# A decoder layer on eight cores: value weighing in one piece of four key tiles per chunk, and the experts' picks first in their step

## The chip, the cores and the metric

One Trainium2 chip, eight cores, each with its own two of the sixteen sequences; the cores do not talk to each other. The metric is device time in microseconds of the slowest core.

## What is computed

x has shape (16, 512, 512), the context (16, 120, 512). Three residual steps, all in float32:

```python
x = x + self_attention(layernorm(x))     # 16 heads of 32, relative position bias
x = x + cross_attention(ctx, ctx, layernorm(x))   # exp feature maps, softmax, fc
x = x + expert_ffn(layernorm(x))
```

Self-attention per head: `softmax(q k^T / sqrt(32) + bias) v`, where the bias comes from a table by the distance of query and key. Cross attention maps values, keys and queries through a small matrix and takes exp(z) and exp(-z), weighs the 120 context rows with a softmax, and multiplies by `fc_w`. The expert layer works on groups of 32 tokens: `logits = x @ controller` (32 experts x 4 sets = 128 columns) plus a tiny tie-breaker; in each group and each column the token with the greatest logit is picked (`perm = logits == max`); the picked tokens go through the expert's two small layers, and the result is sent back to their places.

## The kernel before

Each core holds two sequences of 512 tokens: four token tiles of 128 each, four column blocks of 128 (four heads of 32 in a block). Three stages run one behind the other, each a block of five instruction streams, one per engine, that are ordered by semaphores alone. A stage begins when all engines have left the one before.

**Self-attention** (lines 28 to 776) works in eight chunks, a chunk being one column block of one sequence, that is four heads. A chunk has 16 steps, one for each head and query tile. The order of work is written out by hand. In step n TensorE issues the scores of step n + 2 (`scores`, L376, one 128x512 matmul into one of three banks), then the extra pieces that `pieces(n)` (L67) lists for this step, then the four transposes of the probabilities of step n - 5 (`turn_probs`, L387). VectorE adds the bias of step n and finds the greatest value (`add_bias`, L576, an operation and a short read of its accumulator), and copies every second transposed tile out of PSUM (`take_probs`, L517, of step n - 7). ScalarE takes the exponential of step n (`exponentiate`, L683) and copies the other transposed tiles, ahead of its exponential. `scores` waits until VectorE is through with the step that last used the bank, three steps back; `turn_probs` waits likewise for the copy of three tiles back.

The extra pieces, by r = the step within its chunk: query and key projections of the next chunk but one block in steps 0 to 7 (`Q_AT`, `K_AT`), turning the output of the chunk before last in step 0, and the weighing of the values of the chunk before (`weigh_values`, L398): four key tiles, for each four matmuls that fill one 32-column quarter of the array each (form 128*32) and accumulate into one shared bank. It is cut into two pieces of two key tiles, in steps 9 and 12, and in the last chunk and behind it in steps 9 and 11. When the last piece is done, ScalarE copies the result one step later (`take_output`, L691). The last chunk has the context's features in the place of projections; behind it a tail of steps turns the last probabilities, weighs the last values and makes the query features of cross attention (`turn_queries`, L450).

**Cross attention** (lines 779 to 1205) has 32 steps and a tail of 15. In the tail, the first sequence is normalised and turned for the expert stage, and in step 38 TensorE computes the controller's logits (`expert_logits`, L947) and, behind them, the output matmuls of the last token tile (`fully_connected`, L1001, 24 matmuls). In step 39 VectorE adds that output to the tokens (`add_output`, L1113), takes statistics of a tile (`statistics`, L1051) and, last in the step, makes the picks (`pick_tokens`, L1068): add the tie-breaker, greatest in each group, compare.

**The expert stage** (lines 1208 to 1649) starts with the picks: `turn_picks` (L1411) transposes them, and the tokens are dispatched.

Of the kernel before, what the change touches and what calls it, by code (L numbers as in the profile page):

```python
# [27 lines left out]
def self_attention(nc, x_in, x, w, ident_in, cross):  # L28
# [7 lines left out]
    T, C, G = L // P, D // P, P // DK  # L36
# [6 lines left out]

    Q_AT, K_AT, WEIGH_AT, WEIGH_LAST = (0, 1, 2, 3), (4, 5, 6, 7), (9, 12), (9, 11)
    V_FIRST = 2
    V_PARTS = ({4: (8, 11), 5: (11, 14), 6: (14, 16)},
               {6: (0, 1), 7: (1, 4), 8: (4, 7), 9: (7, 10), 10: (10, 13), 11: (13, 16)})
# [17 lines left out]
    def pieces(n):  # L67

        cc, r = divmod(n, PER)
        if n < 2 * B:  # L70

            half = C // 2 * (n % 2)
            yield ("qk"[n // 2 % 2], 1), range(half, half + C // 2)
        for b, parts in enumerate(V_PARTS):
            if n in parts:
                for p in range(*parts[n]):
                    yield ("v", b, p // C), range(p % C, p % C + 1)
        if 1 < cc < CHUNKS and r == 0:
            yield ("o", cc - 2), range(T)
        if n - LAST in CONTEXT_AT:  # L80
            yield ("cT", CONTEXT_AT.index(n - LAST)), range(C)
        for kind, at in (("kz", KEYS_AT), ("vz", VALUES_AT)):
            if n - LAST in at:
                yield (kind, *divmod(at.index(n - LAST), 2)), range(BY_BANK)
        for kind, at in (("q", Q_AT), ("k", K_AT)):
            if r in at and 0 < cc < CHUNKS - 1:
                k = at.index(r)
                yield (kind, cc + 1), range(k, k + 1)
        weigh_at = WEIGH_AT if cc < CHUNKS - 1 else WEIGH_LAST
        if r in weigh_at and 0 < cc <= CHUNKS:  # L90
            j = weigh_at.index(r)
            yield ("w", cc - 1), range(2 * j, 2 * j + 2)
        if n - LAST == TURN_AT:
            for k in range(C):
                yield ("cx", k), range(T)
        if n - LAST in LAST_OUTPUTS_AT:
            yield ("o", CHUNKS - 2 + LAST_OUTPUTS_AT.index(n - LAST)), range(T)
        if 0 <= n - LAST - QUERIES_AT < PAIRS:
            yield ("cz", n - LAST - QUERIES_AT), range(1)
# [679 lines left out]
def cross_attention(nc, x, w, cross, experts):  # L779
# [4 lines left out]
    P_, B, T, D = x.shape  # L784
# [18 lines left out]
    PICK_AT = LOGITS_AT + 1  # L803
# [34 lines left out]
    with ExitStack() as ctx:  # L838
# [35 lines left out]
        def freed(eng, i):  # L874

            eng.wait_ge(m_free[i % SHARED], i // SHARED + 1)

        def filled(eng, use):
            eng.wait_ge(m_full, use_of[use] + 1)
            return ps_m[use_of[use] % SHARED], m_free[use_of[use] % SHARED]  # L880
# [156 lines left out]
        def on_vector(n):  # L1037
            return n % 2 == 0 or n < VECTOR_TAKES
# [10 lines left out]
        @block.vector  # L1049
        def _(dve):  # L1050
            def statistics(t):  # L1051

                dve.wait_ge(fc_free, t + 1)
                if t >= T:
                    nc.vector.bn_stats(experts.stats[:, t - T, :], x[:, 1, t - T, :]).then_inc(s_stats, 1)
                    return
                nc.vector.bn_stats(stats[:, t, :], x[:, 0, t, :]).then_inc(s_stats, 1)
                if t == T - 1:
                    dve.wait_ge(s_stats, T)
                    for i in range(T):  # L1060
                        nc.vector.bn_aggr(mv[:, i, :], stats[:, i, :]).then_inc(s_mv, 1)

            def normalise(t):
                dve.wait_ge(s_rstd, 1)
                nc.vector.tensor_scalar(experts.xn[0][:, t, :], x[:, 0, t, :], mv[:, t, 0:1], rstd[:, t:t + 1],
                                        ALU.subtract, ALU.mult).then_inc(normed, 1)

            def pick_tokens():  # L1068

                bank, free = filled(dve, ("el",))  # L1070
                by_group = lambda ap: ap.rearrange("p (g t) -> p g t", t=TG)
                dve.wait_ge(ctrl_loaded, 64)
                nc.vector.tensor_tensor(by_group(logit[:]), by_group(bank[:]),
                                        tie[:].unsqueeze(1).to_broadcast([P, L // TG, TG]), ALU.add).then_inc(free, 1)
                freed(dve, use_of["el",])
                nc.vector.tensor_reduce(best[:], by_group(logit[:]), X, ALU.max).then_inc(best_ready, 1)
                dve.wait_ge(best_ready, 1)
                nc.vector.tensor_tensor(by_group(experts.pick[:, 0:L]), by_group(logit[:]),
                                        best[:].unsqueeze(2).to_broadcast([P, L // TG, TG]),
                                        ALU.is_equal).then_inc(picked, 1)  # L1080

            def greatest(n):

                slot = n % PROBS
                dve.wait_ge(s_full, n + 1)
                nc.vector.tensor_reduce(top[:, slot, :],
                                        ps_s[n % SCORE_BANKS][:, 0:G * S].rearrange("p (a s) -> p a s", s=S), X, ALU.max
                                        ).then_inc(top_ready, 1)
                dve.wait_ge(top_ready, n + 1)
                if n >= PROBS:  # L1090
                    dve.wait_ge(exp_done, G * (n - PROBS + 1))
                nc.vector.tensor_scalar(ntop[:, slot, :], top[:, slot, :], -SCALE, None, ALU.mult).then_inc(ntop_ready, 1)  # L1092

            def invert(n):
                dve.wait_ge(exp_done, G * (n + 1))
                if n >= PROBS:
                    dve.wait_ge(prob_ready, n - PROBS + 1)
                nc.vector.reciprocal(rtotal[:, n % PROBS, :], total[:, n % PROBS, :]).then_inc(rtotal_ready, 1)  # L1098

            def take_tokens(b, k):  # L1100
                bank, free = filled(dve, ("x", b, k))
                nc.vector.tensor_copy(xnT[b][:, k, :], bank[:]).then_inc(free, 1)

            def low_output(i):
                bank, free = filled(dve, ("w", i))
                dve.wait_ge(o_high, i + 1)
                half, u = i % 2, i // 2
                space = slice(half * BY_BANK, (half + 1) * BY_BANK)
                nc.vector.tensor_tensor(oT[:, u % 2, 1, space, :].rearrange("p r n -> p (r n)"), bank[:],  # L1109
                                        oT[:, u % 2, 0, space, :].bitcast(F32).rearrange("p r n -> p (r n)"),  # L1110
                                        ALU.subtract).then_inc(free, 1)

            def add_output(u):  # L1113
                dve.wait_ge(fc_full, u + 1)
                dve.wait_ge(x_biased, u + 1)
                b, t = divmod(u, T)
                nc.vector.tensor_tensor(x[:, b, t], x[:, b, t], ps_fc[:], ALU.add).then_inc(fc_free, 1)

            greatest(0)
            for n in range(STEPS + TAIL):  # L1120
                if n + 1 < STEPS:
                    greatest(n + 1)
                if n < STEPS:
                    invert(n)
                m = n - TURN_LAG - 1
                if 0 <= m < STEPS and on_vector(m):
                    take_probs(dve, nc.vector.tensor_copy, m)

                for use in pieces(n - 1):
                    if use[0] == "x":  # L1130
                        take_tokens(*use[1:])
                    elif use[0] == "w":
                        low_output(use[1])
                i = n - FC_AT - 1
                if 0 <= i < FC_PIECES:

                    dve.wait_ge(fc_high, i + 1)
                    some = slice(i * PAIRS // FC_PIECES, (i + 1) * PAIRS // FC_PIECES)
                    nc.vector.tensor_tensor(fc_split[:, 1, some], fc[:, some], fc_split[:, 0, some].bitcast(F32),
                                            ALU.subtract).then_inc(fc_low, 1)  # L1140
                for u, j, _ in fc_pieces(n - 1):
                    if j == FC_PIECES - 1:
                        add_output(u)
                for u, j, _ in fc_pieces(n - 2):
                    if j == FC_PIECES - 1 and u < TILES - 1:
                        statistics(u)
                if 0 <= n - NORM_AT < T:
                    normalise(n - NORM_AT)
                if n == PICK_AT:
                    pick_tokens()  # L1150

        @block.scalar
        def _(act):
# [637 lines left out]
```

## Time and profile before

| what | value |
|---|---|
| runs shown | 469.22 and 469.59 us, median 469.4 |
| profiled execution | 469.8 us |
| its span on the slowest core (core 1) | 468.0 us; the other cores 464.7 to 467.9 |
| TensorE busy | 431.7 us (92% of the span) |
| TensorE weight loads | 326.7 us |
| VectorE busy | 306.2 us (65%) |
| ScalarE busy | 305.8 us (65%) |
| GpSimd busy | 97.7 us (21%) |
| mean granted TensorE clock, core 1 | 0.978 of full |

The span runs from the first to the last instruction of the core; the time of the execution lies 1.8 us above it. Matmul ends are modelled, so distances between starts are safer than durations. One fp32 matmul shows as two records, so a piece of two key tiles for four heads (8 matmuls) has 16. In the rows, PE is TensorE, PEld its weight loads, DVE VectorE, ACT ScalarE, POOL GpSimd; L and a number is the line of the kernel; `x16` counts merged instructions; a bracket at the end gives the idle time of the engine before the row and what ended it. Self-attention fills the span to about 231 us, cross attention to 362 us, the expert stage the rest.

### The profile page before, as it was taken

To read this page: it belongs to the slowest core of one execution; us is meant where nothing else is said; L and a number is where in the kernel's file an instruction comes from. 1 tells how busy PE (TensorE), PEld (TensorE's weight loads), DVE (VectorE), ACT (ScalarE), POOL (GpSimd) and SP (SyncE) were. 2 spreads that over 40 slices of the span, in tenths; PEclk is the share of its full clock that TensorE was granted. 3 is DMA by queue.
4 is the path that set the end of the run, shared out by engine and by line. 5 is a ranking of instruction groups with operands and counts; after the bars stand their busy time and mean duration, and the time that the engine had idled before them with its cause. 6 is when DMAs were issued, how large, how long until landed. Compare 5 with 4: busy or idle time off the path is not lost. (4 is left out here: it accounts for less than half of the span.)

```text
span 468.0 us, 8898 instructions; the slowest of 8 cores (464.7 to 468.0 us)
## 1 busy us (share of the span) xinstructions
PE 431.7 (92%) x2980; PEld 326.7 (70%) x2980; DVE 306.2 (65%) x696; ACT 305.8 (65%) x882; POOL 97.7 (21%) x100
## 2 busy tenths in 40 slices
PE   7899999999999999997968899999896879999995
PEld 5688886867777686864454577777674646999962
DVE  4756488888888797685587456555522734444895
ACT  1544388888888888885597866666320546888750
POOL 2334000141031010102253433445200632000000
PEclk9989999999999999999989999999999899999998
DMA  7888615674868556200082850000000123868324
GB/s 193 240 202 217 141 39 136 167 187 116 177 158 190 126 134 133 49 1 1 13 216 73 244 151 31 2 2 0 2 1 0 30 83 90 217 188 237 80 79 148
DMA packets 41739, 52.63 MB, mean 112 GB/s; under 512 B 5743, under 2 KB 25327, under 8 KB 41695
## 3 DMA queue, kind: packets, MB, share of 16 engines
q1 hardware_dynamic: 39391, 49.96, 42.6%
q10 hardware_dynamic: 2304, 2.10, 1.3%
q8 instruction: 25, 0.41, 0.4%
q14 instruction: 19, 0.16, 0.1%
HBM read 33.17 MB, written 2.10 MB: 75 GB/s over the span
## 5 line engine op out<-in xcount | busy, mean ns | idle before, releaser
L688 ACT ACTIVATE sa_prob<-sa_prob,sa_top 128x512 f32<-128x512 f32 x128 | 91.8, 719 | 19.2 <-DVE sa_top L591 18.6
L591 DVE CUSTOM_DVE_ANT_0 sa_prob<-sa_ps_s,sa_bias 128x512 f32<-128x512 f32 x128 | 84.7, 686 | 18.4 <-PE sa_ps_s L384 13.2
L394 PEld LDWEIGHTS sa_ps_t<-shared_ident,sa_prob 128*128 128x128 f32 x512 | 61.8, 140 | 23.6 <-ACT sa_prob L688 7.6
L394 PE MATMUL sa_ps_t<-shared_ident,sa_prob 128*128 128x128 f32 x512 | 76.8, 274 | 0.7 <-ACT shared_y L529 0.7
L1170 ACT ACTIVATE ca_prob<-ca_ps_s,ca_ntop 128x120 f32<-128x120 f32 x128 | 44.4, 362 | 26.3 <-DVE ca_ntop L1092 25.9
L384 PE MATMUL sa_ps_s<-sa_stack 128*128 128x512 f32 x128 | 60.3, 473 | 0.0
L1012 PE MATMUL ca_ps_fc<-ca_fc_split,ca_oT 128*128 128x512 f32 x192 | 52.4, 412 | 0.0
L529 DVE COPY shared_y<-sa_ps_t 128x512 f32<-128x512 f32 x62 | 42.7, 689 | 14.1 <-PE sa_ps_t L394 13.9
L529 ACT COPY shared_y<-sa_ps_t 128x512 f32<-128x512 f32 x66 | 37.6, 576 | 16.1 <-PE sa_ps_t L394 15.3
L918 POOL TENSOR_TENSOR ca_prob<-ca_prob,ca_rtotal 128x480 f32<-128x480 f32 x32 | 31.6, 987 | 55.2 <-DVE ca_rtotal L1098 55.2
L340 PE MATMUL sa_ps_m<-early_xT_high,sa_w_parts 128*128 128x512 f32 x128 | 40.4, 397 | 0.3 <-DVE sa_xT_low L614 0.3
L1012 PEld LDWEIGHTS ca_ps_fc<-ca_fc_split,ca_oT 128*128 128x128 f32 x192 | 34.1, 189 | 9.1 <-issue 3.0
L1632 ACT ACTIVATE ff_inner<-ff_ps_f,shared_bias 32x32 f32<-32x32 f32 x128 | 35.7, 279 | 7.0 <-PE ff_ps_f L1449 5.5
L304 POOL TENSOR_TENSOR tokens<-tokens,sa_o 128x512 f32<-128x512 f32 x8 | 10.3, 1283 | 137.4 <-DVEq L608 137.4
L1109 DVE TENSOR_TENSOR ca_oT<-ca_ps_m,ca_oT 128x512 fp32r<-128x512 f32 x16 | 11.1, 692 | 39.9 <-ACT ca_oT L1182 39.9
L1571 DVE COPY shared_y<-ff_ps_d 128x256 f32<-128x256 f32 x32 | 19.1, 601 | 25.9 <-PE ff_ps_d L1464 25.9
L1464 PE MATMUL ff_ps_d<-late_f,ff_inner 128*128 128x128 f32 (+1 forms) x192 | 33.5, 311 | 0.4 <-issue 0.4
L411 PE MATMUL sa_ps_m<-shared_y,cross_xn 128*32 128x512 f32 x256 | 30.6, 598 | 1.1 <-ACT shared_y L529 1.1
L984 PE MATMUL ca_ps_t<-shared_ident,ca_prob 128*120 128x128 f32 x128 | 20.8, 287 | 7.5 <-DVE ca_probT L1046 6.5
L1170 ACT ACTIVATION_READ_ACCUMULATOR ca_prob<-ca_ps_s,ca_ntop 128x1 f32 x128 | 26.5, 207 | 0.0
L1449 PEld LDWEIGHTS ff_ps_f<-ff_wide,shared_y 128*128 128x128 f32 x192 | 24.8, 192 | 2.2 <-DVE ff_wide L1499 1.2
L340 PEld LDWEIGHTS sa_ps_m<-early_xT_high,sa_w_parts 128*128 128x128 f32 x128 | 23.8, 189 | 3.7 <-POOL sa_w_parts L285 0.5
(155 smaller groups left out, 784.8 us busy)
## 6 DMA issues: line engine op xcount, KB each, us to landing
sa_stack<-sa_split SPq DMA_DIRECT2D x128, 128.0 KB, 2.4
sa_bias<-in_skewed SPq DMA_DIRECT2D x16, 448.0 KB, 4.6
late_f<-in_f SPq DMA_DIRECT2D x48, 128.0 KB, 3.7
shared_y<-in_f SPq DMA_DIRECT2D x24, 256.0 KB, 4.7
late_f<-in_f SPq DMA_DIRECT2D x16, 256.0 KB, 6.6
ca_fc<-in_fc SPq DMA_DIRECT2D x4, 512.0 KB, 8.3
out<-tokens ACTq DMA_DIRECT2D x16, 128.0 KB, 1.9
tokens<-in_x SPq DMA_DIRECT2D x4, 256.0 KB, 3.8
```

Source lines behind the costliest of these rows:

```text
L340: mm = nc.tensor.matmul(ps_m[i % 2][:], w_parts[:, which, w_part, k, :], xT_parts[x_part][:, b, k, :], start=(k == 0 and term == 0), stop= ...
L384: nc.tensor.matmul(ps_s[n % 3][:], stack[:, hh % STACKS, 0, t * P:(t + 1) * P], stack[:, hh % STACKS, 1, :], start=True, stop=True).then_i ...
L394: tr = nc.tensor.transpose(ps_t[m % 3][:, t * P:(t + 1) * P], prob[:, h % PROBS, t, j * P:(j + 1) * P], ident[:])
L411: mm = nc.tensor.matmul(ps_m[i % 2][a * DK:(a + 1) * DK, :], v[:, b, j, f:f + DK], probT[:, (cc * G + a) % TURNED, j, :], start=(j == 0), ...
L529: copy(probT[:, h % TURNED, j, :], ps_t[m % 3][:]).then_inc(t_free[m % 3], 1)
L591: nc.vector.tensor_tensor_reduce(prob[:, hh % PROBS, t, :], ps_s[n % 3][:], bias[:, h % BIASES, off:off + L], -1.0, -LOWEST, ALU.add, ALU.min,
L688: nc.scalar.activation(tile, tile, ACT.Exp, bias=top[:, n % (2 * T):n % (2 * T) + 1], scale=-1.0, accum_out=total[:, cc, t, a:a + 1]).then ...
L918: nc.gpsimd.tensor_tensor(prob[:, n % PROBS], prob[:, n % PROBS], rtotal[:, n % PROBS].unsqueeze(2).to_broadcast([P, G, S]), ALU.mult).the ...
L1012: mm = nc.tensor.matmul(ps_fc[:], oT[:, u % 2, o_part, r, :], fc_split[:, fc_part, r, :], start=(r == 0 and i == 0), stop=(r == PAIRS - 1 ...
L1170: op = nc.scalar.activation(prob[:, slot, a, :], ps_s[n % SCORE_BANKS][:, a * S:(a + 1) * S], ACT.Exp, bias=ntop[:, slot, a:a + 1], scale= ...
L1464: mm = nc.tensor.matmul(out[:, columns], inner[:, q + i, :], f2_at(m)[:, columns], start=True, stop=True)
L1632: op = nc.scalar.activation(inner[mine, q, a * GROUPS:(a + 1) * GROUPS], ps_f[u % 3][mine, a * GROUPS:(a + 1) * GROUPS], ACT.Relu, bias=bi ...
```

## The change

Two edits. The weighing of a chunk's values is made in one piece of four key tiles, in step 10 of the next chunk, and in step 9 of the last chunk and of the tail. The picks of the experts are made at the head of VectorE's step 39 of cross attention, ahead of the last addition and the statistics, instead of behind them. No instruction and no transfer is added or taken away; ScalarE's copy of the weighed values moves with the piece, from step 13 to step 11, and in the last chunk from step 12 to step 10.

```diff
-    Q_AT, K_AT, WEIGH_AT, WEIGH_LAST = (0, 1, 2, 3), (4, 5, 6, 7), (9, 12), (9, 11)
+    Q_AT, K_AT, WEIGH_AT, WEIGH_LAST = (0, 1, 2, 3), (4, 5, 6, 7), (10,), (9,)
...
         weigh_at = WEIGH_AT if cc < CHUNKS - 1 else WEIGH_LAST
         if r in weigh_at and 0 < cc <= CHUNKS:
             j = weigh_at.index(r)
-            yield ("w", cc - 1), range(2 * j, 2 * j + 2)
+            yield ("w", cc - 1), range(T * j, T * j + T)
...
             greatest(0)
             for n in range(STEPS + TAIL):
+                if n == PICK_AT:
+                    pick_tokens()
                 if n + 1 < STEPS:
                     greatest(n + 1)
...
                 if 0 <= n - NORM_AT < T:
                     normalise(n - NORM_AT)
-                if n == PICK_AT:
-                    pick_tokens()
```

## Rows read from the trace of the kernel before

**Rows 1.** Busy time by stretch: us, engines with instruction counts, granted clock, DMA share, GB/s

```profile
90.00:120.00 30.00, 30.00 (x205) 21.42 (x207) 25.86 (x64) 25.82 (x64) 6.52 (x6) 1.00 0.68 166
```

**Rows 2.** TensorE in order of time around a second piece: start, us, instruction

```profile
98.48 0.48 PE L384 MATMUL sa_ps_s<-sa_stack 128*128 128x512 f32 x1
98.89 1.92 PE L411 MATMUL sa_ps_m<-shared_y,cross_xn 128*32 128x512 f32 x16
100.75 0.66 PE L394 MATMUL sa_ps_t<-shared_ident,sa_prob 128*128 128x128 f32 x4
101.16 0.48 PE L384 MATMUL sa_ps_s<-sa_stack 128*128 128x512 f32 x1
101.47 0.60 PE L394 MATMUL sa_ps_t<-shared_ident,sa_prob 128*128 128x128 f32 x4
101.83 0.48 PE L384 MATMUL sa_ps_s<-sa_stack 128*128 128x512 f32 x1
```

**Rows 3.** Weight loads inside the piece that starts at 94.87, in order of time

```profile
95.32 0.13 PEld L411 LDWEIGHTS sa_ps_m<-shared_y,cross_xn 128*32 128x32 f32 x4 [0.30 <-issue]
95.75 0.13 PEld L411 LDWEIGHTS sa_ps_m<-shared_y,cross_xn 128*32 128x32 f32 x4 [0.30 <-issue]
```

**Rows 4.** VectorE in order of time, behind the piece of rows 2

```profile
101.78 0.69 DVE L591 CUSTOM_DVE_ANT_0 sa_prob<-sa_ps_s,sa_bias 128x512 f32<-128x512 f32 x1 [1.18 <-PE sa_ps_s L384]
102.40 0.08 DVE L591 DVE_READ_ACCUMULATOR2_ANT sa_top<- 128x1 f32 x1
...
103.00 0.68 DVE L591 CUSTOM_DVE_ANT_0 sa_prob<-sa_ps_s,sa_bias 128x512 f32<-128x512 f32 x1
```

**Rows 5.** ScalarE in order of time, behind the piece of rows 2

```profile
100.94 0.59 ACT L697 COPY sa_oT<-sa_ps_m 128x512 f32<-128x512 f32 x1 [0.60 <-PE sa_ps_m L411]
101.64 0.59 ACT L529 COPY shared_y<-sa_ps_t 128x512 f32<-128x512 f32 x1
102.12 0.73 ACT L688 ACTIVATE sa_prob<-sa_prob,sa_top 128x512 f32<-128x512 f32 x1
...
102.84 0.71 ACT L688 ACTIVATE sa_prob<-sa_prob,sa_top 128x512 f32<-128x512 f32 x1
```

**Rows 6.** All engines in order of time, before the first piece

```profile
61.27 0.08 DVE L591 DVE_READ_ACCUMULATOR2_ANT sa_top<- 128x1 f32 x1
...
61.41 0.19 PEld L384 LDWEIGHTS sa_ps_s<-sa_stack 128*128 128x128 f32 x1 [0.22 <-DVE sa_top L591]
```

**Rows 7.** All engines in order of time, last chunk and tail of self-attention

```profile
202.07 1.92 PE L411 MATMUL sa_ps_m<-shared_y,cross_xn 128*32 128x512 f32 x16
...
204.34 0.72 ACT L688 ACTIVATE sa_prob<-sa_prob,sa_top 128x512 f32<-128x512 f32 x1 [0.35 <-DVE sa_top L591]
...
212.00 2.08 PE L394 MATMUL sa_ps_t<-shared_ident,sa_prob 128*128 128x128 f32 x16 [0.68 <-ACT shared_y L529]
...
215.14 3.64 PE L411 MATMUL sa_ps_m<-shared_y,cross_xn 128*32 128x512 f32 x32 [1.06 <-ACT shared_y L529]
...
219.31 1.06 PE L454 MATMUL sa_ps_m<-shared_ident,cross_xn 128*128 128x128 f32 x8 [0.53 <-DVE cross_xn L545]
```

**Rows 8.** All engines in order of time, end of cross attention, start of experts

```profile
352.36 6.16 PE L1012 MATMUL ca_ps_fc<-ca_fc_split,ca_oT 128*128 128x512 f32 x24
...
358.56 0.69 DVE L1117 TENSOR_TENSOR tokens<-tokens,ca_ps_fc 128x512 f32<-128x512 f32 x1 [8.34 <-PE ca_ps_fc L1012]
359.16 0.69 DVE L1055 BATCH_NORM_STATS2 shared_stats<-tokens 128x6 f32<-128x512 f32 x1
...
361.20 0.69 DVE L1078 TENSOR_TENSOR shared_pick<-ca_logit,ca_best 128x512 f32<-128x512 f32 x1
...
362.21 1.09 PE L1418 MATMUL ff_ps_f<-shared_ident,shared_pick 128*128 128x128 f32 x4 [3.69 <-PEq L838]
```

**Rows 9.** Busy time by stretch, columns as in rows 1

```profile
360.00:362.00 2.00, 0.00 (x0) 0.00 (x0) 1.82 (x3) 0.00 (x0) 0.00 (x0) 0.63 0.00 0
...
366.00:368.00 2.00, 2.00 (x7) 1.53 (x6) 1.04 (x2) 0.58 (x1) 0.79 (x1) 0.67 0.00 0
```

## The prediction

> **What bounds the kernel now.** I read the busy times by stretch first, then the instructions in order of time around the two places that change, then the places where an engine had to wait. In the self-attention stretch TensorE is busy for all of 30 us, VectorE and ScalarE for about 25 [rows 1]. TensorE runs through its steps without a gap [rows 2], so in this stage a saved TensorE microsecond is a saved microsecond, as long as the other two keep up. Those two have some 15% in hand over the stage, but not everywhere: a bare step of TensorE (one 128x512 score matmul, four transposes) takes 0.67 us, from the score matmul at 101.16 to that at 101.83 [rows 2], while VectorE needs 1.22 us for an addition of the bias and a copy out of PSUM, 0.61 each, and has three such operations in two steps, about 0.92 a step [rows 4], and ScalarE's (0.72 an exponential, half a copy) about 0.96 [rows 5]. In bare steps TensorE outruns both; in the pieces of value weighing they catch up. At the end of cross attention the order is different: TensorE's last matmuls end at 358.5, then VectorE alone works until 361.89, and all engines start the expert stage at 362.2 [rows 8].
>
> **The weighing piece.** One piece of two key tiles is 16 matmul records. From score matmul to score matmul the step with a piece takes 101.16 - 98.48 = 2.68 us, a bare one 0.67 [rows 2], so a piece adds 2.01 us. Inside a piece each group of four heads follows the one before by 0.43 us (weight loads at 95.32 and 95.75 [rows 3]); four groups are 1.72 us, so 0.29 us of the 2.01 is entering and leaving the 128x32 form: 0.41 us from score to piece where 0.31 is usual, and the same again behind it. One piece of four key tiles adds 2.01 + 1.72 = 3.73 us, two pieces 4.02. The merged form already stands in the trace once, in the tail: 32 records in 3.64 us against 2 x 1.92 [rows 7, 2]. The removal is worth **0.29 us** a chunk. No instruction is added and no transfer moved.
>
> **What the longer piece holds up.** It now stands in step 10. Call S the start of the first score matmul behind it (number 13). TensorE then wants score 17 at S + 4 x 0.67 = S + 2.68. That needs VectorE to be through with score 14, as there are three score banks. VectorE, idle by then, starts score 13 at S + 0.62, as at 101.78 behind 101.16; the next addition follows 1.22 later (a copy lies between), and its accumulator read comes 0.62 after its start [rows 2, 4]: S + 2.46. From such a read to the score matmul that waited for it the trace has 61.41 - 61.27 = 0.14 us [rows 6]; that very row is this wait, 0.22 us long, in a run of bare steps before the first piece. S + 2.60 is 0.08 us before it is wanted: no stall, but barely. ScalarE takes the piece's result at S - 0.22, then a copy 0.70 later, an exponential 0.48 after that, another 0.72, the next copy 0.72 [rows 5]: the copy of transposes 7 starts at S + 2.40, lasts 0.59 and with the same 0.14 frees its bank at S + 3.13. TensorE wants this bank for transposes 10 at S + 2.68 + 0.31 = S + 2.99. So I expect a wait of some 0.12 us there. Net gain per chunk 0.29 - 0.12 = 0.17 us; bounds are 0.29 (no wait) and 0 (both engines 0.2 us later than I work out). Behind the waiting instruction only TensorE's own queue stands; in the eight projection steps that follow TensorE needs 1.4 us a step, so the others catch up. Six chunks (the weighing of chunks 0 to 5): **-1.0 us**, bounds 0 and -1.7.
>
> The Trainium skill (TensorEngine Tiling (Array Packing), section PSUM Bottleneck) says that packing speeds up TensorE but not the emptying of PSUM, which may then become the limit. It speaks against the edit: by it the gain would be 0 and the sum would be 1.0 us smaller; the 0.22 us wait in [rows 6] agrees with it in kind.
>
> **The last chunk** has the pieces in steps 9 and 11, now one in step 9. There ScalarE is asked for the result already in its step 10: it is free at 204.34 + 0.72 = 205.06 [rows 7], but the piece now ends 1.72 us later than a short one that starts at 202.07, and its result is taken at 202.07 + 1.86 + 1.72 + 0.19 = 205.84 (1.86 and 0.19 from piece to transposes to ScalarE, as at 98.89, 100.75 and 100.94 [rows 2, 5, 7]). ScalarE loses 0.78 us. The tail hangs on ScalarE: TensorE waits for its copy at 212.00 and starts the tail's piece at 215.14; with 0.8 us more that piece ends at 219.6. The query transposes behind it come at 219.31, after 0.53 us of waiting for VectorE [rows 7], so about 0.3 us of the 0.8 reaches the end: **+0.3 us**, bounds -0.3 (the saved piece) and +0.8.
>
> **The picks.** The three pick operations run after TensorE's last matmuls, behind the addition and the statistics, and end at 361.20 + 0.69 = 361.89 [rows 8]. They need the logits, which TensorE finishes before it starts the last 24 matmuls at 352.36. Moved to the head of their step they have until 358.56, and VectorE idles 8.34 us there, which is the cover; without it they would cost the same 2.1 us again. What queues behind them is the last addition, which could not start before 358.56 anyhow. VectorE then ends with the statistics at 359.16 + 0.69 = 359.85 instead of 361.89: **-2.04 us**. The expert stage starts when all engines have left the block; from 360 to 362 none but VectorE is busy and no DMA runs [rows 9], so the start moves by the whole amount. Bounds: 0 (if another engine held the block) and -2.1.
>
> **Sum.** -2.04 - 1.0 + 0.3 = -2.7 us. The profiled execution took 469.8 us (span 468.0); the median of the runs shown is 469.4, 0.4 below it. So 469.4 - 2.7 = **466.7 us**.
>
> **Rivals.**
> *The wait eats the merged piece.* If VectorE or ScalarE is 0.2 us later than worked out, TensorE stands for 0.29 us in bare steps and the chunks gain nothing: 469.4 - 2.04 + 0.3 = 467.7. For it speaks that my margin for score 17 is 0.08 us.
> *No wait at all.* The chunks keep 6 x 0.29: 469.4 - 2.04 - 1.7 + 0.3 = 466.0.
> *The other side: starvation that is not made up.* The piece is 1.72 us longer, with only two scores ahead for VectorE. If the idle time it causes is not regained in the projection steps, each chunk grows. The whole edit is a loss from a net (2.04 - 0.3) / 6 = 0.29 us a chunk; at 0.5 it is 469.4 - 1.74 + 3.0 = 470.7. Against it: 15% slack on both engines [rows 1].
> *The picks bring nothing,* because something else holds the end of the block: 469.4 - 0.7 = 468.7. Nothing in [rows 8] speaks for it.
>
> **How the numbers follow.** Forecast 0.45, clock 0.20, no wait 0.13, wait eats the piece 0.14, starvation 0.05, picks without effect 0.03. The range reaches from clock and no wait together, with 1.5 us from the clock (466.7 - 0.7 - 1.5 = 464.5), to the picks-without-effect case (468.7); left out are the clock's far bound, starvation and half of the last case, about 0.15. A measurement of this kernel can tell about 2% from no change, 9.4 us; no case reaches that, so 0.97 for within 2%, and 0.015 for either side.
>
> **What would show it.** Right: 16 weighing groups in one stretch of about 3.6 us a chunk, with the distance from the score matmul ahead to the one behind about 4.4 us; a wait of at most 0.2 us on TensorE within the five bare steps behind it; six chunks each 0.1 to 0.3 us shorter; the three picks between 352.5 and 356 of today's time line, and the first transposes of the expert stage 1.65 us behind the last output matmul. Wrong: waits of 0.3 us or more for VectorE's additions or ScalarE's copies behind each piece, or a gap ahead of the expert stage that is still over 3 us. The prediction fails most likely at the last chunk and at the clock.

## The result, and the profile after

The changed kernel takes 467.28 us (median of 11 runs, 466.43 to 468.55), the kernel before 469.62 us (10 runs, 469.22 to 470.81): a ratio of 0.9949, 95% interval 0.9937 to 0.9962, so 2.3 us or 0.5% less. The forecast was 466.7 us with a range of 464.5 to 468.7. The profiled execution of the changed kernel took 467.28 us; its slowest core (core 2) spans 465.5 us, the others 463.1 to 465.3. TensorE is busy for 429.4 us, VectorE for 305.2, ScalarE for 304.5 and GpSimd for 98.2; the mean granted clock of core 2 is 0.985.

The next table cuts the span at the first start of a line (of L384 also the last), as the median over the cores that ran undisturbed: in the runs of e1 to e4 most executions had a die at a lowered clock, so these kernels are read from the other cores alone (behind the last score two cores in e2, six in the others).

| kernel | first score to first output turn (L421) | to last score (L384) | to cross attention (L974) | to logits (L953) | to turned picks (L1418) | to the experts' inner layer (L1449) |
|---|---|---|---|---|---|---|
| before | 52.1 | 125.6 | 23.3 | 117.7 | 12.9 | 31.1 |
| changed | 51.9 | 125.2 | 24.0 | 117.8 | 10.85 | 30.3 |
| e1, picks alone | 52.1 | 125.6 | 23.3 | 117.9 | 10.9 | 30.3 |
| e2, weighing alone | 52.0 | 125.1 | 24.0 | 117.7 | 12.9 | 30.9 |
| e3, before with the gap filled | 52.1 | 125.6 | 23.3 | 117.9 | 12.9 | 30.3 |
| e4, last chunk kept | 52.1 | 125.4 | 23.3 | 117.8 | 10.9 | 30.3 |

So 2.05 us come from the picks, 0.8 us from the front of the expert stage, and self-attention, where 0.7 us had been forecast, gives nothing: 0.6 us less in its first two columns, 0.7 more in the third. The same by chunk, from output turn to output turn (L421 in step 0 of a chunk, in step 13 of chunk 7, and in the tail):

| kernel | chunks 2 to 5, each | chunk 6 | chunk 7 to its step 13 | on to the tail's |
|---|---|---|---|---|
| before | 20.75 | 21.58 | 21.36 | 13.39 |
| changed | 20.64 | 21.82 | 21.15 | 14.08 |
| e4, last chunk kept | 20.63 | 21.78 | 21.44 | 13.38 |
| f3, chunk 6 kept as well | 20.59 to 20.66 | 21.59 | 21.37 | 13.37 |

**A middle chunk.** All engines of the changed kernel in order of time around a merged piece (core 2):

```profile
94.51 0.47 PE L384 MATMUL sa_ps_s<-sa_stack 128*128 128x512 f32 x1
...
94.92 3.64 PE L411 MATMUL sa_ps_m<-shared_y,cross_xn 128*32 128x512 f32 x32
...
98.49 0.66 PE L394 MATMUL sa_ps_t<-shared_ident,sa_prob 128*128 128x128 f32 x4
...
98.68 0.59 ACT L697 COPY sa_oT<-sa_ps_m 128x512 f32<-128x512 f32 x1 [0.95 <-PE sa_ps_m L411]
...
98.90 0.48 PE L384 MATMUL sa_ps_s<-sa_stack 128*128 128x512 f32 x1
...
99.53 0.69 DVE L591 CUSTOM_DVE_ANT_0 sa_prob<-sa_ps_s,sa_bias 128x512 f32<-128x512 f32 x1 [1.54 <-PE sa_ps_s L384]
...
101.34 0.57 ACT L529 COPY shared_y<-sa_ps_t 128x512 f32<-128x512 f32 x1
...
101.58 0.48 PE L384 MATMUL sa_ps_s<-sa_stack 128*128 128x512 f32 x1
...
102.02 0.42 PEld L394 LDWEIGHTS sa_ps_t<-shared_ident,sa_prob 128*128 128x128 f32 x4 [0.28 <-issue]
102.05 0.63 PE L394 MATMUL sa_ps_t<-shared_ident,sa_prob 128*128 128x128 f32 x4
...
102.44 0.48 PE L384 MATMUL sa_ps_s<-sa_stack 128*128 128x512 f32 x1
```

From score to score the piece takes 98.90 - 94.51 = 4.39 us; S is 98.90. VectorE starts at S + 0.63, score 17 at S + 2.68: on time. Then TensorE stands: transposes 10 start 0.47 us behind score 17 where a bare step has 0.32. ScalarE's copy of transposes 7 starts at S + 2.44, lasts 0.57, and 0.14 later TensorE goes on: 102.05. This view names no releaser for the idle time ("issue"), so here it is the times that point to ScalarE; e5 below tests it. It is a wait of 0.15 us, and the step as a whole is 102.44 - 101.58 = 0.86 us instead of 0.67. So 0.19 of the 0.29 us saved is given back, and each chunk keeps 0.10 us by these rows, 0.11 by the chunk table.

**Chunk 6.** Its steps 14 and 15 also transpose the context (L428), which no other chunk does, and ScalarE empties these banks (L725). TensorE and ScalarE there, first of the kernel before (core 1), then of the changed kernel (core 2):

```profile
185.13 0.57 PE L428 MATMUL sa_ps_m<-shared_ident,shared_pick 120*128 120x120 f32 x4
...
186.53 0.56 ACT L725 ACTIVATE sa_raw<-sa_ps_m 128x480 f32<-128x480 f32 x1
...
187.30 0.60 PE L421 MATMUL sa_ps_m<-shared_ident,sa_oT 128*128 128x128 f32 x4
...
188.78 1.15 PE L443 MATMUL sa_ps_m<-sa_raw,cross_fm 128*128 128x120 f32 x8 [0.88 <-ACT sa_raw L725]
```

```profile
183.81 0.57 PE L428 MATMUL sa_ps_m<-shared_ident,shared_pick 120*128 120x120 f32 x4
...
185.81 0.55 ACT L725 ACTIVATE sa_raw<-sa_ps_m 128x480 f32<-128x480 f32 x1
...
186.51 0.63 PE L421 MATMUL sa_ps_m<-shared_ident,sa_oT 128*128 128x128 f32 x4 [0.36 <-ACT sa_raw L725]
...
187.44 0.57 ACT L725 ACTIVATE sa_raw<-sa_ps_m 128x480 f32<-128x480 f32 x1
...
188.07 1.15 PE L443 MATMUL sa_ps_m<-sa_raw,cross_fm 128*128 128x120 f32 x8 [0.93 <-ACT sa_raw L725]
```

ScalarE comes to the first of these banks 2.00 us after its transposes start, instead of 1.40, and TensorE waits for it ahead of L421 too. From the first L428 to L421, the end of the chunk in the table, it is 2.70 us instead of 2.17; less the 0.29 us that the merged piece saves, this is the 0.24 us of the table. From the first L428 to L443 it is 4.26 us instead of 3.65.

**Last chunk and tail**, against [rows 7]:

```profile
201.35 3.64 PE L411 MATMUL sa_ps_m<-shared_y,cross_xn 128*32 128x512 f32 x32
...
205.11 0.59 ACT L697 COPY sa_oT<-sa_ps_m 128x512 f32<-128x512 f32 x1 [0.68 <-PE sa_ps_m L411]
...
210.18 1.06 PE L394 MATMUL sa_ps_t<-shared_ident,sa_prob 128*128 128x128 f32 x8 [0.83 <-ACT shared_y L529]
...
212.07 2.08 PE L394 MATMUL sa_ps_t<-shared_ident,sa_prob 128*128 128x128 f32 x16 [0.83 <-ACT shared_y L529]
...
215.20 3.64 PE L411 MATMUL sa_ps_m<-shared_y,cross_xn 128*32 128x512 f32 x32 [1.06 <-ACT shared_y L529]
...
219.59 2.00 PE L454 MATMUL sa_ps_m<-shared_ident,cross_xn 128*128 128x128 f32 x12 [0.16 <-ACT sa_oT L697]
```

From the start of the piece in step 9 to the transposes that wait for ScalarE it was 212.00 - 202.07 = 9.93 us [rows 7]; it is 212.07 - 201.35 = 10.72, or 0.79 more. ScalarE stands 0.68 us for the longer piece.

**End of cross attention**, against [rows 8]:

```profile
352.57 6.16 PE L1012 MATMUL ca_ps_fc<-ca_fc_split,ca_oT 128*128 128x512 f32 x24
353.17 0.69 DVE L1073 TENSOR_TENSOR ca_logit<-ca_ps_m,shared_tie 128x512 f32<-128x512 f32 x1 [2.75 <-PE ca_ps_m L953]
353.89 0.69 DVE L1076 TENSOR_REDUCE ca_best<-ca_logit 128x16 f32<-128x512 f32 x1
354.62 0.69 DVE L1078 TENSOR_TENSOR shared_pick<-ca_logit,ca_best 128x512 f32<-128x512 f32 x1
358.76 0.69 DVE L1117 TENSOR_TENSOR tokens<-tokens,ca_ps_fc 128x512 f32<-128x512 f32 x1 [3.46 <-PE ca_ps_fc L1012]
359.37 0.69 DVE L1055 BATCH_NORM_STATS2 shared_stats<-tokens 128x6 f32<-128x512 f32 x1
...
360.37 0.63 PE L1418 MATMUL ff_ps_f<-shared_ident,shared_pick 128*128 128x128 f32 x4 [1.65 <-PEq L838]
```

The picks stand under TensorE's last matmuls, VectorE still idles 3.46 us behind them, and TensorE's gap is 1.65 us instead of 3.69. From the start of L1012 to the turned picks it is 7.80 us instead of 9.85.

**The clock.** Busy time by stretch, columns as in [rows 1], two stretches of core 2 that answer to [rows 9]:

```profile
360.00:362.00 2.00, 1.50 (x12) 1.29 (x12) 1.02 (x3) 1.65 (x4) 0.98 (x2) 1.00 0.19 50
...
366.00:368.00 2.00, 0.84 (x3) 0.30 (x2) 2.00 (x4) 1.67 (x5) 1.01 (x1) 1.00 0.00 0
```

It holds 2.4 GHz. In the profile of before the granted clock falls to 1.2 GHz on each of the eight cores, with 0.50 to 0.55 as the mean of the lowest stretch between 358 and 368 us. On four cores it falls within the gap, on the other four 0.9 to 1.0 us behind its end. It stays low for 6.8 us on two cores, which take 31.6 and 31.7 us to the inner layer, and for 3.4 us on the six others, which take 30.8 to 31.1. In the changed kernel it falls on one core alone, core 3, and there later. The same view of core 3:

```profile
364.00:366.00 2.00, 1.38 (x6) 0.60 (x4) 2.00 (x5) 1.60 (x4) 0.33 (x1) 1.00 0.00 0
366.00:368.00 2.00, 1.14 (x4) 0.86 (x4) 1.42 (x4) 1.10 (x2) 2.00 (x2) 0.85 0.00 0
368.00:370.00 2.00, 2.00 (x6) 1.52 (x6) 0.98 (x2) 0.59 (x1) 2.00 (x3) 0.50 0.26 97
```

Its picks were turned at 359.05 after the same gap of 1.65 us, at full clock; it fell 8 us later, and its way to the inner layer took 31.6 us.

### The profile page after: what moved, and what is told of

Same layout as the page of the kernel before. It is cut to its first block and busy times, and to the rows that moved or that the text cites. A ratio compares the mean times of both kernels' runs of the same rounds, so it can differ in the third digit from the quotient of the medians.

```text
span 465.5 us, 8898 instructions; the slowest of 8 cores (463.1 to 465.5 us)
## 1 busy us (share of the span) xinstructions
PE 429.4 (92%) x2980; PEld 324.5 (70%) x2980; DVE 305.2 (66%) x696; ACT 304.5 (65%) x882; POOL 98.2 (21%) x100
## 5 line engine op out<-in xcount | busy, mean ns | idle before, releaser
L384 PE MATMUL sa_ps_s<-sa_stack 128*128 128x512 f32 x128 | 60.2, 473 | 0.0
L1012 PE MATMUL ca_ps_fc<-ca_fc_split,ca_oT 128*128 128x512 f32 x192 | 52.5, 412 | 0.0
L529 ACT COPY shared_y<-sa_ps_t 128x512 f32<-128x512 f32 x66 | 37.6, 577 | 13.9 <-PE sa_ps_t L394 12.9
L918 POOL TENSOR_TENSOR ca_prob<-ca_prob,ca_rtotal 128x480 f32<-128x480 f32 x32 | 31.6, 987 | 55.7 <-DVE ca_rtotal L1098 55.7
L1012 PEld LDWEIGHTS ca_ps_fc<-ca_fc_split,ca_oT 128*128 128x128 f32 x192 | 34.1, 189 | 9.1 <-issue 3.0
L411 PE MATMUL sa_ps_m<-shared_y,cross_xn 128*32 128x512 f32 x256 | 29.1, 595 | 1.1 <-ACT shared_y L529 1.1
L1449 PEld LDWEIGHTS ff_ps_f<-ff_wide,shared_y 128*128 128x128 f32 x192 | 24.8, 192 | 2.3 <-DVE ff_wide L1499 1.2
```

The lines of the kernel that those rows point to most:

```text
L384: nc.tensor.matmul(ps_s[n % 3][:], stack[:, hh % STACKS, 0, t * P:(t + 1) * P], stack[:, hh % STACKS, 1, :], start=True, stop=True).then_i ...
L529: copy(probT[:, h % TURNED, j, :], ps_t[m % 3][:]).then_inc(t_free[m % 3], 1)
L918: nc.gpsimd.tensor_tensor(prob[:, n % PROBS], prob[:, n % PROBS], rtotal[:, n % PROBS].unsqueeze(2).to_broadcast([P, G, S]), ALU.mult).the ...
L1012: mm = nc.tensor.matmul(ps_fc[:], oT[:, u % 2, o_part, r, :], fc_split[:, fc_part, r, :], start=(r == 0 and i == 0), stop=(r == PAIRS - 1 ...
L1449: mm = nc.tensor.matmul(out[:, 0:P], f1_at(q)[:, k, :], taken[:, k, :, q, :], start=(k == 0), stop=(k == C - 1))
```

## The experiments

### e1 and e2: one edit alone

e1 is the changed kernel with the weighing put back; e2 is the kernel before with the weighing merged.

```diff
 e1, against the changed kernel
-    ... WEIGH_AT, WEIGH_LAST = ..., (10,), (9,)
+    ... WEIGH_AT, WEIGH_LAST = ..., (9, 12), (9, 11)
-            yield ("w", cc - 1), range(T * j, T * j + T)
+            yield ("w", cc - 1), range(2 * j, 2 * j + 2)
```

> Only the picks are moved; the weighing stays in two pieces. Theory A (the picks give 2.05 us and, through a shorter idle gap, about 0.8 us more at the front of the expert stage by the clock; the merged weighing gives nothing net): logits to expert stage 10.85 us instead of 12.9, expert stage to its first inner layer 30.3 us instead of 31.1 on most cores, self-attention as before; about 467.0 us against 469.6, at least as fast as the full change. Theory B (the merged weighing carries 0.7 us of the gain, as the prediction had it): 468.0 us, 0.7 us slower than the full change.

> Only the weighing is merged; the picks stay behind. Theory A: the six middle chunks are 0.1 us shorter each, the last chunk and the tail give it back (last score to cross attention 24.0 us instead of 23.3): 469.6 us, within 0.3 of the kernel before; expert stage as before (12.9 and 31.1). Theory B: the merged weighing is a gain by itself, 0.7 us: 468.9 us.

Measured: the two undisturbed executions of e1 took 466.4 and 466.8 us beside 470.7 for the kernel before. The median span of an undisturbed core is 467.2 us before, 464.1 in e1, 467.3 in e2. The picks alone bring everything (the 0.8 us at the front of the expert stage too, 30.3 us), the weighing alone nothing. The edits don't touch each other.

### e3: the gap filled, the picks not moved

The kernel before with three matmuls more behind the last output matmuls, into a bank that nobody reads there.

```diff
+                    if u == TILES - 1:
+                        for _ in range(3):
+                            nc.tensor.matmul(ps_s[0][:], ctrl[:, 0, :], xnT[0][:, 0, :], start=True, stop=True)
```

> The kernel before with three more 128x512 matmuls behind the last output matmuls of cross attention, into a score bank that nobody reads any more, so that TensorE is busy for about 2.6 of the 3.7 us in which VectorE makes the picks. Theory A (the clock): logits to expert stage stays 12.9 us, the granted clock stays at its upper level there, and expert stage to first inner layer falls from 31.1 to 30.3 us: about 469.0 us. Rival (the 0.8 us comes from the moved picks in another way, not from the clock): 31.1 us stays, 469.6 us.

TensorE and VectorE of e3 at the end of cross attention (core 0), and the stretches as above:

```profile
357.07 2.74 PE L1038 MATMUL ca_ps_s<-cross_xnT,ca_ctrl 128*128 128x512 f32 x6
...
359.91 0.69 DVE L1081 TENSOR_TENSOR shared_pick<-ca_logit,ca_best 128x512 f32<-128x512 f32 x1
360.92 0.63 PE L1421 MATMUL ff_ps_f<-shared_ident,shared_pick 128*128 128x128 f32 x4 [1.11 <-PEq L838]
```

```profile
360.00:362.00 2.00, 1.08 (x10) 1.11 (x11) 1.01 (x2) 1.10 (x3) 0.43 (x2) 1.00 0.01 3
362.00:364.00 2.00, 1.42 (x8) 1.04 (x7) 1.97 (x8) 1.08 (x3) 2.00 (x2) 1.00 0.42 128
```

The picks still end the block and the way to them is still 12.9 us, but the gap is 1.11 us, the clock stays at 1.00, and the way to the inner layer is 30.3 us instead of 31.1. That holds for five of the six undisturbed cores. On core 6 the clock falls all the same, 8.7 us behind the turning of the picks, and the way is 31.3 us:

```profile
370.00:372.00 2.00, 2.00 (x6) 1.44 (x5) 1.07 (x2) 0.59 (x1) 2.00 (x3) 0.50 0.35 77
```

The median core spans 466.0 us, 1.2 less than before; the table places 0.8 of it, the rest is not placed. So the second gain of the moved picks is the clock's, not the picks' own.

### e4 and f3: two pieces where the merged one costs

```diff
 e4, against the changed kernel
-    ..., (10,), (9,)
+    ..., (10,), (9, 11)
-            yield ("w", cc - 1), range(T * j, T * j + T)
+            yield ("w", cc - 1), range(j * T // len(weigh_at), (j + 1) * T // len(weigh_at))
 f3, against e4
-        weigh_at = WEIGH_AT if cc < CHUNKS - 1 else WEIGH_LAST
+        weigh_at = (9, 12) if cc == CHUNKS - 2 else WEIGH_AT if cc < CHUNKS - 1 else WEIGH_LAST
```

> The full change, but the last chunk and the tail keep their two pieces in steps 9 and 11. Theory A (the last chunk's single piece delays ScalarE and with it the tail): last score to cross attention is back at 23.3 us, the middle chunks keep their 0.1 us each: about 466.7 us, 0.6 less than the full change. Rival (the tail is late because of what the middle chunks leave behind): 24.0 us stays and the time is that of the full change, 467.3.

> The changed kernel with the weighing of chunks 0 to 4 merged (step 10 of chunks 1 to 5), but two pieces in steps 9 and 12 of chunk 6 and in 9 and 11 of the last chunk and the tail. Theory: chunk 6 loses 0.2 us under the merged piece, because its transposes of the context in steps 14 and 15 wait for ScalarE, which is late behind the merged piece; with two pieces there chunk 6 is 21.58 us again (21.78 to 21.82 merged), and the median core ends 0.5 us ahead of the kernel with the picks alone (5 x 0.11): before less 3.4 us. Rival (chunk 6 is longer for another reason, such as the piece of the chunk ahead): chunk 6 stays at 21.8, before less 3.2 us or fewer.

e4: the way from the last score to cross attention is 23.3 us again, and the median core spans 463.6 us, 0.5 less than e1. f3: chunk 6 is 21.59 us again. TensorE and ScalarE of f3 in chunk 6 (core 0):

```profile
184.42 0.57 PE L428 MATMUL sa_ps_m<-shared_ident,shared_pick 120*128 120x120 f32 x4
...
185.81 0.56 ACT L725 ACTIVATE sa_raw<-sa_ps_m 128x480 f32<-128x480 f32 x1
...
188.07 1.15 PE L443 MATMUL sa_ps_m<-sa_raw,cross_fm 128*128 128x120 f32 x8 [0.88 <-ACT sa_raw L725]
```

With two pieces ScalarE is there after 1.39 us instead of 2.00, L421 doesn't wait, and from L428 to L443 it is 3.65 us instead of 4.26. Both losses belong to the chunk in which the merged piece stands.

### f1 and f2: the changed kernel and the picks alone, side by side

No edit of their own: f1 is the changed kernel, f2 is e1.

> The changed kernel itself, for one chip with the runs beside it. Theory: median span of its cores 3.0 us under that of the kernel before (picks -2.05, clock -0.8 where the clock holds, self-attention about 0 to -0.2), the time 2.3 to 3 us less, as the slowest core sometimes loses the clock's part. Rival, as the prediction had it (weighing -0.7, clock 0): the same time, but a chunk sum of self-attention 0.7 us shorter, which the stage table would show.

> The change with the weighing put back to two pieces of two key tiles; only the picks are moved. Theory (the weighing brings nothing): 2.9 us less than the kernel before, within 0.3 us of the changed kernel on the same chip, self-attention at 52.1 / 125.6 / 23.3 us by stage. Rival (the weighing is worth 0.7 us, the clock nothing): 2.0 us less than before and 0.7 us behind the changed kernel.

On this chip (before 472.38 us): f1 0.9928 (0.9912 to 0.9945), f2 0.9915 (0.9902 to 0.9928), f3 0.9917 (0.9903 to 0.9931). The whole change is not ahead of the picks alone, and f3 is level with them: its five merged chunks are worth about 0.5 us by the table (five times 0.11), which these intervals don't separate. The mean span of a core is 468.9 us before, 465.5 in f1, 465.4 in f2, 465.1 in f3, each with a standard error of 0.2. The gain against before is larger here than on the first chip (0.9949), and f2 is 4.1 us ahead of before where 2.9 were expected; why is open. One stretch differs on this chip: on all cores of f2, f3 and f4 and on six of f1 the granted clock is 0.81 of full for 9 to 16 us between 35 and 57 us, and the first column of the stage table, 52.1 by the expectation, is 53.9 us in f2 at the median. The kernel before was not profiled here, so what this stretch does to the comparison is not shown.

### e5, e6 and f4: where the wait goes

e5 has ScalarE take the weighed values two steps later, e6 has the piece in step 12, f4 in step 9 (with the last chunk as in e4).

```diff
 e5: in ScalarE's step n
-                for use in whole_at.get(n - 1, ()): ... take_output(use[1])
+                for use in whole_at.get(n - 3, ()): ... take_output(use[1])
 e6: WEIGH_AT = (12,)
 f4: WEIGH_AT, WEIGH_LAST = (9,), (9, 11)
```

> The full change, but ScalarE takes the weighed values out of their bank two steps later (behind its copies of transposes 5 and 7 instead of ahead of them), in all chunks. Theory A (the gain of the merged piece is lost because this copy, asked for 1.7 us later than a short piece would allow, makes ScalarE late for the bank that transposes 10 need): the wait at transposes 10 is gone, the middle chunks fall from 20.64 to about 20.46 us, the chunk before last loses its extra 0.24 us; last score to cross attention at most 24.0 us. Some 1 to 1.5 us less than the full change on an undisturbed core (462.5 to 463 where the full change has 464.0). Rival (VectorE's lateness, or the bank itself, is what costs): 20.64 us stays.

> The full change with the single piece of the middle chunks in step 12 instead of 10. What is tested is where TensorE's bare steps run into the other engines. By the trace, VectorE is busy with the low part of the keys in its step 9 and comes to score 10 only then, so the score matmul of step 11 would have to wait about 1 us for its bank; behind the piece only three bare steps are left and nothing should wait. Theory A: the wait goes ahead of the piece and is larger, a chunk takes 21.2 to 21.6 us, 3 us more in all than the full change. Rival (only the steps behind a piece matter): 20.46 us a chunk, 1 us less than the full change.

> The changed kernel with the merged piece a step earlier, in step 9 of chunks 1 to 6, and two pieces in the last chunk and the tail. The transposes right behind the piece are then VectorE's to copy, not ScalarE's. Theory (ScalarE, which takes the weighed values first, is what TensorE waits for): ScalarE has one copy less in the five steps behind the piece but TensorE has six bare steps instead of five; the wait of 0.15 us goes from transposes 10, and another of 0.1 to 0.5 us comes in the sixth step, ahead of the projections: chunk 20.5 to 20.9 us. Rival 1 (VectorE's lag decides): the sixth bare step adds 0.25 us to VectorE's lag and a score matmul waits for it: chunk 20.8 or more. Rival 2: no wait at all, 20.46 us.

e5: 473.03 us, 1.0043 (1.0026 to 1.0060) of before; 0.5 us longer a chunk (21.13), where 20.46 was expected. TensorE and ScalarE behind the piece (core 2):

```profile
99.51 0.48 PE L384 MATMUL sa_ps_s<-sa_stack 128*128 128x512 f32 x1
...
99.84 0.59 ACT L529 COPY shared_y<-sa_ps_t 128x512 f32<-128x512 f32 x1 [1.92 <-PE sa_ps_t L394]
...
101.75 0.57 ACT L697 COPY sa_oT<-sa_ps_m 128x512 f32<-128x512 f32 x1
...
102.44 0.59 ACT L529 COPY shared_y<-sa_ps_t 128x512 f32<-128x512 f32 x1
...
103.17 0.63 PE L394 MATMUL sa_ps_t<-shared_ident,sa_prob 128*128 128x128 f32 x4 [0.49 <-ACT shared_y L529]
```

I had miscounted: the delayed copy (L697) still stands ahead of the copy of transposes 7, and now inside the bare steps, while ScalarE idles 1.92 us behind the piece. That copy starts at 99.51 + 2.93 instead of S + 2.44, and transposes 10 begin 0.98 us behind score 17, 0.66 late. The wait follows ScalarE's copy: that it is the cause is shown, in the direction that costs.

e6: 471.49 us in one execution (before 471.0 on this chip), chunks of 21.06 to 21.13 us and one of 21.38 (21.2 to 21.6 expected). The wait goes ahead of the piece, where a score, due at 97.21, now waits for VectorE:

```profile
97.84 0.50 PE L384 MATMUL sa_ps_s<-sa_stack 128*128 128x512 f32 x1 [0.39 <-DVE sa_top L591]
```

f4: 468.9 us, 0.9928 (0.9915 to 0.9942); chunks of 20.60 to 20.67 us, but for one of 20.87 on core 0 and one of 20.93 on core 1, in which the granted clock is 0.81 of full for 3 us. Six bare steps follow the piece; TensorE and VectorE in the last of them (core 0):

```profile
101.70 0.48 PE L384 MATMUL sa_ps_s<-sa_stack 128*128 128x512 f32 x1
...
102.40 0.08 DVE L591 DVE_READ_ACCUMULATOR2_ANT sa_top<- 128x1 f32 x1
...
102.54 0.50 PE L384 MATMUL sa_ps_s<-sa_stack 128*128 128x512 f32 x1
```

Nothing waits for ScalarE here; instead the next score comes 0.84 us after the last, 0.14 us behind VectorE's read: the same price at another bank. So the theory of the size held (20.5 to 20.9), and the rival named the right engine with too large a price. In each of the three steps that were tried TensorE waits for one of the two emptying engines, with the piece in step 9 or 10 behind it and for 0.2 us, in step 12 ahead of it and for 0.6.

### e7 and e8: no better

e7 is e4 with e5's delay in the middle chunks and one matmul in the gap, e8 the same without the matmul.

> What the theory would build: single piece in step 10 of the middle chunks with ScalarE's copy two steps later, last chunk and tail in two pieces as before, picks first, and one more 128x512 matmul behind the last output matmuls of cross attention, so that TensorE idles for about 0.8 us less ahead of the expert stage. Expected: 20.46 us a chunk, 23.3 us from the last score to cross attention, 10.85 and 30.3 us at the expert stage on all cores: about 462.3 us on an undisturbed core, 465.5 for the execution. If the copy is not the cause: 463.5 on a core, as with the last chunk kept.

> The kernel e7 without the extra matmul. Theory A (the 1.65 us gap is short enough on most cores, not on all): per core the same as e7 but for one core in eight with 31.6 instead of 30.3 us from the start of the expert stage to its first inner layer; the execution 0 to 0.5 us slower than e7. Rival (the shortened gap is always short enough): no difference.

e7 took 471.4 us where 465.5 was expected, 1.0009 (0.9992 to 1.0027) of before, and e8 472.1, 1.0027 (1.0012 to 1.0041): e5's delay costs 0.5 us a chunk in both. The way to the inner layer is 30.3 us on all cores with and without the matmul, as e8's rival had it. Three cores of e5, two of e7 and four of e8 need a further 1.6 us in chunk 7. They are the cores whose granted clock falls to 1.2 GHz there, for 3.4 us, and no other core's does. Core 0 of e5, and below it core 2, which keeps its clock:

```profile
192.00:194.00 2.00, 2.00 (x10) 1.90 (x9) 0.70 (x2) 1.75 (x4) 0.00 (x0) 0.50 0.00 0
192.00:194.00 2.00, 2.00 (x19) 1.96 (x18) 0.70 (x2) 1.68 (x4) 0.50 (x1) 1.00 0.04 8
```

Why it falls on these cores is open.

## Why the prediction was right or wrong

**The picks: right.** -2.04 forecast, -2.05 measured, with the picks at 353.17 to 355.3 and the gap of 1.65 us as forecast, in the changed kernel and in e1.

**The clock: wrong, and the rival was there.** The sum has no term for the clock; "*The clock stays up*" was a rival with a chance of 0.20 and 0.5 us. It came true: 0.8 us at the median, with the clock kept on 7 of 8 cores; that the clock is the cause is shown by e3. The 0.5 was priced from the four transposes alone; the way to the inner layer gives the whole. The rule of the Trainium skill (TensorE: Matmul & The Clock Gate, section Why this matters for your kernels), no idle gaps between bursts of matmuls, pointed to it. On five of six cores e3 agrees: a gap of 1.11 us instead of 3.69, nothing else changed there, clock 1.00 where [rows 9] has 0.63. The chance should have been well above 0.20.

**The merged piece: right in place, its net too large.** The piece is 4.39 us (4.40 forecast), score 17 is on time with VectorE at S + 0.63, and the wait is at transposes 10 for ScalarE's copy of transposes 7, as worked out. It is 0.15 us, not 0.12, and 0.04 more are lost in the step, so a chunk keeps 0.11 and not 0.17. (The prediction's "*16 weighing groups*" are 16 matmuls, which show as 8 groups of four records.)

**"*Six chunks*": the step that failed.** Chunk 6 was counted as a gain of 0.17 because "*in the eight projection steps that follow ... the others catch up*". But no projection follows the piece in chunk 6: its steps 14 and 15 transpose the context, into banks that ScalarE empties, and chunk 7 begins with the context's features. The price is +0.24, and f3 shows that two pieces there take it back. So five times -0.11 and +0.24 are -0.3, where -1.0 was forecast.

**The last chunk: right in kind.** ScalarE's 0.78 us show as 0.79 on the way to the wait of [rows 7]. Of these 0.3 was to reach the end; from 201.35 to the tail's piece and on to its output turn (L421, which went from 222.05 to 221.74) the way is 20.39 us instead of 19.98, so 0.4 did; by the chunk table (-0.21, +0.69) it is 0.5. e4 confirms the place.

**The sum.** The weighing was forecast at -0.7 and is worth about +0.2 (-0.3 and +0.5); the clock was forecast at 0 and gives -0.8. The two errors, 0.9 and 0.8 us, happen to cancel, and only by this luck does a forecast of -2.7 stand beside a measured -2.3. The terms as measured give -2.05 - 0.8 + 0.2 = -2.65 on a core that keeps its clock; the slowest of eight cores sets the time, and not each of them does. At the median core of the two profiled executions the span fell by more, from 467.2 to 464.1 us. Another 0.3 of that stands behind the start of the inner layer (74.3 us before, 73.95 after at the median), where the granted clock falls and rises once more between 454 and 463 us, on six cores before and on three after; that the edit did this is not shown. How the last 0.3 us of the time divide is not shown either.

The rule on packing (the Trainium skill, TensorEngine Tiling (Array Packing), section PSUM Bottleneck), that the emptying of PSUM may become the limit, was costed as a gain of 0 for the edit. e2, with nothing gained in the sum, agrees with it, though a middle chunk keeps 0.11 of its 0.29 us; in e5, e6 and f4 the engine that TensorE waits for is ScalarE or VectorE, by the step.

## What to carry to other kernels

When a change shortens an idle gap of TensorE, price the clock of the work behind it too, over the whole way until the clock is back. Where TensorE runs ahead of the engines that empty its banks, pooling its extra work lengthens the run of bare steps behind it; here 0.19 of the 0.29 us saved came back as a wait. Check each special chunk by itself for what stands in the bare steps. A total that comes out right says little for its terms: an experiment per edit showed here that one edit made all of the gain.

## What was not expected of the hardware

After gaps of 3.69 us all eight cores of the kernel before fell to 1.2 GHz, in the gap or up to 1.0 us behind it; after 1.65 us none of the changed kernel's fell within 8 us of the gap. Three of the 40 cores in the profiles of the changed kernel, f1, f2, f3 and f4 took 31.4 to 31.6 us to the inner layer instead of 30.3. On these three the clock falls 8.3 to 8.5 us behind the turning of the picks, behind stretches in which TensorE was busy for 1.1 to 1.4 of 2 us. Core 6 of e3 does the same at 8.7 us with a gap of 1.11 us, so this later fall came with either length of the gap. Why these cores and not the others is open.

The same fall of the clock cost different amounts: 0.4 to 0.8 us where it lasted 3.4 us ahead of the inner layer in the kernel before, 1.1 to 1.3 us on the three cores above, and 1.6 us in chunk 7 of e5, e7 and e8, where it lasted as long. In chunk 3 of the kernel before, VectorE starts behind the second piece 0.99 us after the score matmul instead of 0.63, on each core; no run explains it.
